# Expert stage of a graph kernel: the router's sum inside the output product, and a new order on ScalarE and VectorE

## Chip, cores and metric

The kernel runs on one core of a Trainium2 chip. The metric is the device time of one launch in microseconds; three timed runs are at hand. The engines are called as in the profile: PE (TensorE; PEld is its weight load), ACT (ScalarE), DVE (VectorE), POOL (GpSimd), SP (the queue that issues loads and stores).

## What is computed

128 graphs of 128 nodes with 512 features go through an attention layer and then through a layer of experts, both with a residual and a layer norm. The changed part is the second layer:

```python
def _L1_gnn_ref(x, adj, router_w, router_b, expert_w, bn_gamma, bn_beta):
    scores = x.mean(axis=1) @ router_w + router_b      # x: output of the first layer
    top1 = jnp.argmax(scores, axis=-1)                 # one of 4 experts for each graph
    W = expert_w[top1]
    support = jnp.einsum('bnh,bhk->bnk', x, W)
    out = jnp.einsum('bnm,bmk->bnk', adj, support)
    # sums of out and out*out over all graphs of an expert -> mean, var
    y = (out - m) * inv * bn_gamma[top1][:, None, :] + bn_beta[top1][:, None, :]
    return jax.nn.relu(y)
```

## The kernel before

Three stages follow each other: attention (to about 2145 us), the expert stage (`expert_phase`, about 2150 to 2703 us), and the batch norm with the last layer norm. Only the expert stage is edited. Each engine runs its own program written out by hand; semaphores alone tie them together. A step t handles one graph. A loop body holds eight steps (two rounds of `UNROLL` = 4), the last eight are written out behind the loop, and two steps ahead of the loop are prepared by hand.

For a graph, `y = (adj x)` is made first, transposed: features on the partitions, nodes along the columns (`y_product`, L668, four matmuls of 129 columns in f32, in two instructions each; the 129th column comes from a column of ones and gives the sum over nodes, the node sum that the router wants). Then `y W` for the chosen expert (`out_product`, L687): both factors are split into a high and a low part of type fp32r, and three passes of four matmuls of 512 columns add up in a bank of PSUM (`ps_o`).

In step t the engines do, in this order:

- PE: `y_product(t+2)`; `out_product(t)`; the register load of the expert of t+1 (`load_expert`, L678); `router_scores(t+2)` (L674): one matmul with a single column of ones as weights, that sums the part scores over the partitions.
- ACT: `y_high(t+2)` (L718, the high part of y from PSUM); then, when DVE has copied the output of t, its square (L736).
- DVE: `y_low(t+2)`: the node sums copied from PSUM (L744) and the low part of y (L746); `part_scores(t+2)`: products of node sums and router weights (L752, both operands in SBUF) and their sum (L757); in the steps with s = 3, one of four, the copy of the last step's output to the ring `kept` (L802), from SBUF to SBUF; the copy of the output bank to `out` (L810), when PE has finished the product; `route(t+2)`: scores (L763), largest (L768), its place (L771), and the expert's number to `expert_row` (L773), each waiting for the one before.
- POOL: adds `out` to the sum of its expert (L835) when the copy is done, and the square to the sum of squares (L839).
- SP: loads x and adj four steps ahead, stores `out` of three steps of four (the fourth stays in `kept`).

The tiles y, node_sum and out have four places, ps_y and ps_o two, part_score and ps_scores one.

Of the kernel before, what the change touches and what calls it, by code (L numbers as in the profile page):

```python
# [18 lines left out]
F32 = mybir.dt.float32  # L19
# [3 lines left out]
ACT = mybir.ActivationFunctionType  # L23
AX_X = mybir.AxisListType.X

P = 128
# [3 lines left out]
UNROLL = 4  # L30
# [521 lines left out]
def expert_phase(nc, io, W_hi, W_lo, w_stage, expert_w_in, ones, expert_row, kept, out_sum, out_sq,  # L552
# [4 lines left out]
    C = D // P  # L557
    HALF = C // 2
    ROUNDS = 2
    with ExitStack() as ctx:  # L560
# [6 lines left out]
        def y_of(s):  # L567

            both = ps_y[s % 2][:, :, 0:HALF * (P + 1)].rearrange("p b (c n) -> p b c n", c=HALF)
            return both[:, :, :, 0:P], both[:, :, :, P:P + 1]  # L570

        def halves_of(ring, s):
            return ring[:, s].rearrange("p (b c n) -> p b c n", b=2, c=HALF)
# [9 lines left out]
        node_sum = sb("node_sum", [P, UNROLL, C])  # L583
        products = sb("products", [P, E, C])
        part_score = sb("part_score", [P, E])
        scores = sb("scores", [1, 8])
# [3 lines left out]
        sq = sb("g_sq", [P, 2, D])  # L590

        ps_y = [ctx.enter_context(nc.psum_tensor(f"ps_y{i}", [P, 2, D], F32)) for i in range(2)]
        ps_scores = ctx.enter_context(nc.psum_tensor("ps_scores", [1, E], F32))
        ps_o = [ctx.enter_context(nc.psum_tensor(f"ps_o{i}", [P, D], F32)) for i in range(2)]

        router_in = sem("router_in")
# [27 lines left out]
        def exists(step, last, ahead):  # L624
            return not last or step + ahead < B
# [32 lines left out]
        @block.tensor  # L658
        def _(pe):
            def y_product(t, s, rnd):  # L660


                pe.wait_ge(x1_in[s], rnd * 16 + 16)
                pe.wait_ge(adj_in[s], rnd * 16 + 16)
                pe.wait_ge(y_lo_done, t + 1)
                for c in range(C):
                    dst = ps_y[s % 2][:, c // HALF, c % HALF * (P + 1):(c % HALF + 1) * (P + 1)]
                    mm = pe.matmul(dst, x1[:, s, c * P:(c + 1) * P], adj_t[:, s, :], start=True, stop=True)  # L668
                mm.then_inc(y_ps, 1)

            def router_scores(t, s):
                pe.wait_ge(part_done, t + 1)
                pe.wait_ge(expert_done, t + 1)
                pe.matmul(ps_scores[:, :], ones[:, 0:1], part_score[:, :],  # L674
                          start=True, stop=True).then_inc(scores_ps, 1)

            def load_expert(t):
                return pe.value_load(expert_row[0:1, bass.ds(t, 1)], min_val=0, max_val=E - 1)  # L678

            def out_product(t, s, e):  # L680
                p = s % 2
                pe.wait_ge(y_lo_done, t + 3)
                pe.wait_ge(out_done, t + 1)
                of_expert = [w[:, bass.ds(e, 1)].rearrange("p a c n -> p (a c) n") for w in (W_hi, W_lo)]
                todo = [(a, w, k) for a, w in passes(y_hi, y_lo, *of_expert) for k in range(C)]
                for m, (a, w, k) in enumerate(todo):
                    mm = pe.matmul(ps_o[p][:, :], a[:, s, k * P:(k + 1) * P], w[:, k, :],  # L687
                                   start=m == 0, stop=m == len(todo) - 1)
                mm.then_inc(out_ps, 1)

            pe.wait_ge(filled, 5)
            pe.wait_ge(router_in, 32)
            for s in range(2):
                y_product(s, s, 0)
                router_scores(s, s)
            pe.wait_ge(e_lo_done, E)

            loaded = []

            def body(t, s, i, last, ends):  # L700
                pe.wait_ge(expert_done, t + 2)
                if exists(t, last, 2):
                    y_product(t + 2, (s + 2) % UNROLL, i + (s + 2) // UNROLL)
                out_product(t, s, loaded.pop() if loaded else load_expert(t))
                if not ends:

                    pe.wait_ge(expert_done, t + 3)
                    loaded.append(load_expert(t + 1))
                if exists(t, last, 2):
                    router_scores(t + 2, (s + 2) % UNROLL)  # L710

            for_steps(pe, body)

        @block.scalar
        def _(act):
            def y_high(t, s):
                act.wait_ge(y_ps, t + 1)
                nc.scalar.activation(halves_of(y_hi, s), y_of(s)[0], ACT.Copy).then_inc(y_hi_done, 1)  # L718

            def cut_weights(e):  # L720
                act.wait_ge(expert_w_in[e], 16)
                nc.scalar.activation(W_hi[:, e], staged[e], ACT.Copy).then_inc(e_hi_done, 1)

            cut_weights(0)
            cut_weights(1)
            for s in range(2):
                y_high(s, s)
            for e in range(2, E):
                cut_weights(e)

            def body(t, s, i, last, ends):
                if exists(t, last, 2):
                    y_high(t + 2, (s + 2) % UNROLL)
                act.wait_ge(out_done, t + 3)
                act.wait_ge(sqsum_done, t + 1)
                nc.scalar.activation(sq[:, s % 2], out[:, s], ACT.Square).then_inc(sq_done, 1)  # L736

            for_steps(act, body)

        @block.vector  # L740
        def _(dve):
            def y_low(t, s):
                dve.wait_ge(y_hi_done, t + 1)
                nc.vector.tensor_copy(node_sum[:, s].rearrange("p (b c n) -> p b c n", b=2, n=1),  # L744
                                      y_of(s)[1]).then_inc(node_sum_done, 1)
                nc.vector.tensor_tensor(halves_of(y_lo, s), y_of(s)[0], halves_of(y_hi, s).bitcast(F32),  # L746
                                        ALU.subtract).then_inc(y_lo_done, 1)

            def part_scores(t, s):

                dve.wait_ge(node_sum_done, t + 1)
                nc.vector.tensor_tensor(products[:, :, :],  # L752
                                        node_sum[:, s, :].unsqueeze(1).to_broadcast([P, E, C]),
                                        router_w[:, :, :].rearrange("p c e -> p e c"),
                                        ALU.mult).then_inc(products_done, 1)
                dve.wait_ge(products_done, t + 1)
                nc.vector.tensor_reduce(part_score[:, :], products[:, :, :], AX_X, ALU.add).then_inc(part_done, 1)  # L757

            def route(t):


                dve.wait_ge(scores_ps, t + 1)
                nc.vector.scalar_tensor_tensor(out=scores[:, 0:E], in0=ps_scores[:, :], scalar=1.0 / P,  # L763
                                               in1=router_b[:, :], op0=ALU.mult,
                                               op1=ALU.add).then_inc(scores_done, 1)
                dve.wait_ge(scores_done, t + 1)
                dve.sem_inc(route_go, 1)
                nc.vector.max(best[:, :], scores[:, :]).then_inc(best_done, 1)  # L768
                dve.wait_ge(best_done, t + 1)
                dve.sem_inc(route_go, 1)  # L770
                nc.vector.max_index(best_at[:, :], best[:, :], scores[:, :]).then_inc(best_at_done, 1)  # L771
                dve.wait_ge(best_at_done, t + 1)
                nc.vector.tensor_copy(expert_row[:, bass.ds(t, 1)], best_at[:, 0:1]).then_inc(expert_done, 1)  # L773
# [13 lines left out]
            dve.wait_ge(filled, 5)  # L787
            dve.wait_ge(router_in, 32)
            for s in range(2):
                y_low(s, s)  # L790
                part_scores(s, s)
                route(s)
            for e in range(2, E):
                rest_of_weights(e)

            def body(t, s, i, last, ends):
                if exists(t, last, 2):
                    y_low(t + 2, (s + 2) % UNROLL)
                    part_scores(t + 2, (s + 2) % UNROLL)
                if is_kept(s - 1):  # L800
                    dve.wait_ge(out_done, t + 2)
                    nc.vector.tensor_copy(kept[:, bass.ds(i, 1), :].rearrange("p a n -> p (a n)"),  # L802
                                          out[:, s - 1]).then_inc(kept_done, 1)
                dve.wait_ge(out_ps, t + 1)
                if is_kept(s):
                    dve.wait_ge(kept_done, i + 1)
                else:
                    dve.wait_ge(out_stored[s], i * 16 + 16)
                dve.wait_ge(sum_done, t + 1)
                nc.vector.tensor_copy(out[:, s], ps_o[s % 2][:, :]).then_inc(out_done, 1)  # L810
                if exists(t, last, 2):
                    route(t + 2)

            for_steps(dve, body)

# [364 lines left out]
```

## Time and profile before

| what | value |
|---|---|
| median of three timed runs | 3113.16 us (3112.61 to 3113.67) |
| span of the profiled execution | 3111.7 us |
| busy over the span: PE, DVE, ACT, POOL | 86%, 76%, 47%, 44% |
| mean granted TensorE clock | 0.929 |

The span goes from the first to the last instruction of one profiled execution; beside it no further time of that execution is given. Busy shares are averages over three stages that differ, so the expert stage has to be read by itself: first by windows, then by waits, then one step on each engine in order of time. In a row of the timeline stand start and duration in us, engine, line and operation, the tile written and those read, the size, and in brackets how long the engine had been idle before it and what ended that.

### The profile page before, as it was taken

The page shows a single profiled execution, that of the slowest core. Times are in us where ns is not written, and L with a number is a line of the kernel's source. Part 1 is how long each engine was busy: PE and PEld are TensorE (multiplying, and loading weights), DVE is VectorE, ACT ScalarE, POOL GpSimd, SP SyncE. Part 2 cuts the span into 40 slices and gives each one's busy share as a digit, 9 for nine tenths or more (in the row PEclk, how much of TensorE's full clock was granted, in tenths as well). Part 3 has the DMA queues.
Part 4 walks back from the last instruction along what each step waited for, and adds up shares of the span by engine and source line. Part 5 has one row for each costly group of instructions (what it writes and reads, how often), then busy time and mean ns, then how long its engine had stood idle before and what let it go on. Part 6 is the DMA issues. An engine that isn't in the chain of part 4 may idle for free. (4 is left out here: it accounts for less than half of the span.)

```text
span 3111.7 us, 78411 instructions
## 1 busy us (share of the span) xinstructions
PE 2667.0 (86%) x22402; PEld 2175.6 (70%) x22403; DVE 2372.4 (76%) x9058; ACT 1474.4 (47%) x5257; POOL 1363.7 (44%) x1168
## 2 busy tenths in 40 slices
PE   8999999999999999999999999996999999910000
PEld 7888888888888888888888888884777777710000
DVE  5777777777777777777777777775777777599998
ACT  4555555555555555555555555553222222212222
POOL 2333333433433333333334333332656665567775
PEclk9999999999999999999999999996999999855555
DMA  4111111111111111111111111112343343458776
GB/s 142 48 48 58 51 47 55 51 47 55 51 53 52 48 58 47 51 55 51 47 55 51 48 57 48 57 38 70 124 131 120 123 131 119 135 172 258 252 247 210
DMA packets 169425, 277.29 MB, mean 89 GB/s; under 512 B 19378, under 2 KB 52146, under 8 KB 168882
## 3 DMA queue, kind: packets, MB, share of 16 engines
q1 hardware_dynamic: 150962, 243.36, 25.0%
q10 hardware_dynamic: 18432, 33.56, 2.8%
q8 instruction: 14, 0.23, 0.0%
q14 instruction: 17, 0.14, 0.0%
HBM read 184.57 MB, written 92.27 MB: 89 GB/s over the span
## 5 line engine op out<-in xcount | busy, mean ns | idle before, releaser
L529 POOL TENSOR_TENSOR probs<-probs,row_scale 128x512 f32<-128x512 f32 x512 | 562.6, 1099 | 1294.2 <-DVE row_scale L418 1281.4
L324 ACT ACTIVATE probs<-neg_s,neg_max 128x128 f32<-128x128 f32 x2048 | 792.8, 390 | 82.0 <-DVE neg_max L394 82.0
L394 DVE CUSTOM_DVE_ANT_0 neg_s<-att_bank,neg_bias 128x128 f32<-128x128 f32 x2048 | 442.6, 286 | 139.1 <-PE att_bank L201 139.0
L324 ACT ACTIVATION_READ_ACCUMULATOR probs<-neg_s,neg_max 128x1 f32 x2048 | 385.2, 188 | 0.0
L352 ACT ACTIVATE probs_t<-att_bank 128x512 f32<-128x512 f32 x256 | 153.0, 598 | 459.8 <-PE att_bank L239 459.8
L403 DVE TENSOR_REDUCE abs_max<-neg_s 128x4 f32<-128x512 f32 x512 | 340.3, 665 | 0.0
L178 PE MATMUL att_bank<-xt_hi,att_w_hi 128*128 128x256 f32 x2048 | 329.5, 284 | 11.2 <-DVE att_w_lo L373 11.2
L460 DVE TENSOR_TENSOR o_lo<-att_bank,o_hi 128x512 fp32r<-128x512 f32 x128 | 88.5, 692 | 318.2 <-ACT o_hi L355 318.2
L178 PE MATMUL att_bank<-xt_lo,att_w_hi 128*128 128x256 f32 x2048 | 330.1, 284 | 0.0
L178 PE MATMUL att_bank<-xt_hi,att_w_lo 128*128 128x256 f32 x2048 | 329.9, 284 | 0.0
L178 PEld LDWEIGHTS att_bank<-xt_hi,att_w_hi 128*128 128x128 f32 x2048 | 291.0, 192 | 20.6 <-issue 10.8
L239 PE MATMUL att_bank<-ident,probs 128*128 128x128 f32 x2048 | 297.6, 278 | 8.2 <-POOL probs L529 8.2
L239 PEld LDWEIGHTS att_bank<-ident,probs 128*128 128x128 f32 x2048 | 239.3, 142 | 69.6 <-issue 33.2
L178 PEld LDWEIGHTS att_bank<-xt_lo,att_w_hi 128*128 128x128 f32 x2048 | 283.4, 193 | 0.0
L178 PEld LDWEIGHTS att_bank<-xt_hi,att_w_lo 128*128 128x128 f32 x2048 | 283.1, 192 | 0.0
L835 POOL TENSOR_TENSOR out_sum<-out_sum,g_out 128x512 f32 x128 | 165.5, 1293 | 228.0 <-DVE g_out L810 227.9
L736 ACT ACTIVATE g_sq<-g_out 128x512 f32<-128x512 f32 x128 | 80.9, 632 | 382.0 <-DVE g_out L810 382.0
L1102 ACT ACTIVATE n_out<-n_z,n_nb,n_rstd 128x512 f32<-128x512 f32 x128 | 104.1, 813 | 301.4 <-POOL n_nb L1092 243.3
L418 DVE SCALAR_TENSOR_TENSOR row_scale<-abs_max,inv_sum 128x4 f32<-128x4 f32 x512 | 185.1, 362 | 23.3
L187 PE MATMUL att_bank<-att_w_lo,xt_hi 128*128 128x512 f32 x512 | 201.3, 435 | 0.0
L247 PE MATMUL att_bank<-probs_t,v_sb 128*32 128x128 f32 x4096 | 192.8, 284 | 0.8 <-DVE probs_t L448 0.8
L187 PE MATMUL att_bank<-att_w_hi,xt_lo 128*128 128x512 f32 x512 | 188.4, 450 | 0.0
(116 smaller groups left out, 5355.4 us busy)
## 6 DMA issues: line engine op xcount, KB each, us to landing
xt_stage<-in_x_t SPq DMA_DIRECT2D x64, 512.0 KB, 3.6
x_nat<-in_x SPq DMA_DIRECT2D x128, 256.0 KB, 2.6
x_scratch<-x SPq DMA_DIRECT2D x128, 256.0 KB, 2.0
g_x<-x_scratch SPq DMA_DIRECT2D x128, 256.0 KB, 2.8
n_x<-x_scratch SPq DMA_DIRECT2D x128, 256.0 KB, 3.5
out_x<-n_out ACTq DMA_DIRECT2D x128, 256.0 KB, 4.1
y_scratch<-g_out SPq DMA_DIRECT2D x96, 256.0 KB, 2.0
n_y<-y_scratch SPq DMA_DIRECT2D x96, 256.0 KB, 3.3
```

The source lines that it names most:

```text
L178: mm = pe.matmul(dst, w[:, which, k, c * P:(c + 1) * P], x[:, par, k, :], start=m == 0, stop=m == len(todo) - 1)
L187: mm = pe.matmul(bank[b][:, :], x[:, par, k, j * P:(j + 1) * P], w[:, V, k, :], start=m == 0, stop=m == len(todo) - 1)
L239: mm = pe.transpose(bank[c][:, r * P:(r + 1) * P], probs[:, h * P:(h + 1) * P], ident[:, :])
L247: mm = pe.matmul(bank[BANK_O][r * HD:(r + 1) * HD, c * P:(c + 1) * P], v_sb[:, s, h * HD:(h + 1) * HD], probs_t[:, h * P:(h + 1) * P], sta ...
L324: nc.scalar.activation(probs[:, h * P:(h + 1) * P], neg_s[:, h * P:(h + 1) * P], ACT.Exp, bias=neg_max[:, h:h + 1], scale=-1.0, accum_out= ...
L352: nc.scalar.activation(probs_t[:, c * D:(c + 1) * D], bank[c][:, :], ACT.Copy).then_inc(pt_odd, 1)
L394: nc.vector.tensor_tensor_reduce(neg_s[:, h * P:(h + 1) * P], bank[r][:, c * P:(c + 1) * P], neg_bias[:, s % 2], 1.0, BIG, ALU.add, ALU.mi ...
L403: nc.vector.tensor_reduce(abs_max[:, heads], neg_s[:, c * D:(c + 1) * D].rearrange("p (h m) -> p h m", h=HC), AX_X, ALU.max, apply_absolut ...
L418: nc.vector.scalar_tensor_tensor(out=row_scale[:, heads], in0=abs_max[:, heads], scalar=0.0, in1=inv_sum[:, heads], op0=ALU.is_gt, op1=ALU ...
L529: nc.gpsimd.tensor_tensor(part, part, by, ALU.mult).then_inc(probs_done, 1)
L835: nc.gpsimd.tensor_tensor(acc, acc, out[:, s], ALU.add).then_inc(sum_done, 1)
L1102: nc.scalar.activation(outs[:, s], z[:, s], ACT.Identity, bias=nb[:, u, k:k + 1], scale=rstd[:, u, k:k + 1]).then_inc(out_done, 1)
```

## The change

The router's matmul takes all 128 columns of ones as weights (so all 128 rows of its result are the same) and is issued behind eight of the twelve matmuls of the output product of step t; before, it came behind the product and the register load. ACT takes the copy of the node sums from DVE and does it ahead of `y_high`. On DVE the order of a step becomes part_scores(t+2), kept copy, y_low(t+2), route(t+2), copy of the output bank.

```diff
-        ps_scores = ctx.enter_context(nc.psum_tensor("ps_scores", [1, E], F32))
+        ps_scores = ctx.enter_context(nc.psum_tensor("ps_scores", [P, E], F32))
...
-                pe.matmul(ps_scores[:, :], ones[:, 0:1], part_score[:, :],
+                pe.matmul(ps_scores[:, :], ones[:, :], part_score[:, :],
                           start=True, stop=True).then_inc(scores_ps, 1)
...
-            def out_product(t, s, e):
+            def out_product(t, s, e, after_two_passes):
...
                 for m, (a, w, k) in enumerate(todo):
+                    if m == 2 * C:
+                        after_two_passes()
...
-                out_product(t, s, loaded.pop() if loaded else load_expert(t))
+
+                def routed():
+                    if exists(t, last, 2):
+                        router_scores(t + 2, (s + 2) % UNROLL)
+
+                out_product(t, s, loaded.pop() if loaded else load_expert(t), routed)
                 if not ends:
 
                     pe.wait_ge(expert_done, t + 3)
                     loaded.append(load_expert(t + 1))
-                if exists(t, last, 2):
-                    router_scores(t + 2, (s + 2) % UNROLL)
...
             def y_high(t, s):
                 act.wait_ge(y_ps, t + 1)
+                nc.scalar.activation(node_sum[:, s].rearrange("p (b c n) -> p b c n", b=2, n=1),
+                                     y_of(s)[1], ACT.Copy).then_inc(node_sum_done, 1)
                 nc.scalar.activation(halves_of(y_hi, s), y_of(s)[0], ACT.Copy).then_inc(y_hi_done, 1)
...
             def y_low(t, s):
                 dve.wait_ge(y_hi_done, t + 1)
-                nc.vector.tensor_copy(node_sum[:, s].rearrange("p (b c n) -> p b c n", b=2, n=1),
-                                      y_of(s)[1]).then_inc(node_sum_done, 1)
...
-                nc.vector.scalar_tensor_tensor(out=scores[:, 0:E], in0=ps_scores[:, :], scalar=1.0 / P,
+                nc.vector.scalar_tensor_tensor(out=scores[:, 0:E], in0=ps_scores[0:1, :], scalar=1.0 / P,
...
             for s in range(2):
+                part_scores(s, s)
                 y_low(s, s)
-                part_scores(s, s)
                 route(s)
...
             def body(t, s, i, last, ends):
                 if exists(t, last, 2):
-                    y_low(t + 2, (s + 2) % UNROLL)
                     part_scores(t + 2, (s + 2) % UNROLL)
                 if is_kept(s - 1):
...
+                if exists(t, last, 2):
+                    y_low(t + 2, (s + 2) % UNROLL)
+                    route(t + 2)
                 dve.wait_ge(out_ps, t + 1)
...
                 nc.vector.tensor_copy(out[:, s], ps_o[s % 2][:, :]).then_inc(out_done, 1)
-                if exists(t, last, 2):
-                    route(t + 2)
```

## Rows read from the trace of the kernel before

**Rows 1.** The page's head: span from first to last instruction.

```profile
span 3111.7 us, 78411 instructions
```

**Rows 2.** Windows: stretch, length, busy us by engine, clock, DMA share, GB/s.

```profile
core 0: us, PE busy (x) PEld busy (x) DVE busy (x) ACT busy (x) POOL busy (x), PEclk, DMA share, GB/s
...
2114.00:2124.00 10.00, 9.00 (x86) 6.19 (x87) 6.95 (x28) 3.19 (x11) 3.96 (x5) 0.66 0.08 28
2200.00:2690.00 490.00, 477.08 (x2574) 370.53 (x2573) 356.30 (x1200) 135.47 (x234) 297.36 (x235) 1.00 0.39 124
```

**Rows 3.** Waits of 2200 to 2690: total us, times, longest.

```profile
PEld ps_scores L674 <- DVE part_score L757: 41.4, 102, 0.4
```

**Rows 4.** Timeline of DVE, first copy and that of step 125.

```profile
2173.27 0.69 DVE L810 COPY g_out<-ps_o 128x512 f32<-128x512 f32 x1 [3.14 <-PE ps_o L687]
...
2696.41 0.69 DVE L810 COPY g_out<-ps_o 128x512 f32<-128x512 f32 x1 [0.33 <-PE ps_o L687]
```

**Rows 5.** Timeline of DVE, one step with a kept copy.

```profile
2416.69 0.69 DVE L810 COPY g_out<-ps_o 128x512 f32<-128x512 f32 x1 [0.68 <-PE ps_o L687]
2417.29 0.14 DVE L763 SCALAR_TENSOR_TENSOR scores<-ps_scores,router_b 1x4 f32<-1x4 f32 x1
...
2418.24 0.14 DVE L773 COPY expert_row<-best_at 1x1 uint32 x1
...
2418.64 0.68 DVE L746 TENSOR_TENSOR y_lo<-ps_y,y_hi 128x512 fp32r<-128x512 f32 x1
2419.24 0.99 DVE L752 TENSOR_TENSOR products<-node_sum,router_w 128x16 f32<-128x16 f32 x1
2420.26 0.17 DVE L757 TENSOR_REDUCE part_score<-products 128x4 f32<-128x16 f32 x1
2420.39 0.43 DVE L802 COPY kept<-g_out 128x512 f32 x1
2420.73 0.69 DVE L810 COPY g_out<-ps_o 128x512 f32<-128x512 f32 x1
```

**Rows 6.** Timeline of POOL, the same step.

```profile
2417.63 1.29 POOL L835 TENSOR_TENSOR out_sum<-out_sum,g_out 128x512 f32 x1 [1.87 <-DVE g_out L810]
2418.88 1.30 POOL L839 TENSOR_TENSOR out_sq<-out_sq,g_sq 128x512 f32 x1
```

**Rows 7.** Timeline of ACT, the same step: the square.

```profile
2417.41 0.64 ACT L736 ACTIVATE g_sq<-g_out 128x512 f32<-128x512 f32 x1 [3.08 <-DVE g_out L810]
```

**Rows 8.** Timeline of PE's weight loads around the same step.

```profile
2415.16 0.89 PEld L687 LDWEIGHTS ps_o<-exp_w_hi,y_lo 128*128 128x128 f32 x4
2416.41 0.09 PEld L674 LDWEIGHTS ps_scores<-part_score,ones 128*1 128x1 f32 x2 [0.37 <-DVE part_score L757]
2416.54 0.97 PEld L668 LDWEIGHTS ps_y<-adj_t,g_x 128*128 128x128 f32 x8
2417.42 0.76 PEld L687 LDWEIGHTS ps_o<-exp_w_hi,y_hi 128*128 128x128 f32 x4
...
2419.16 0.89 PEld L687 LDWEIGHTS ps_o<-exp_w_hi,y_lo 128*128 128x128 f32 x4
```

**Rows 9.** Line L752 over all steps: shortest, median, longest in ns.

```profile
L752 DVE TENSOR_TENSOR products<-node_sum,router_w x128: 176/904/991, 2155.7 to 2695.0; 128x16 f32<-128x16 f32 x128
```

**Rows 10.** Timeline of DVE and of POOL at the attention stage's end.

```profile
2116.00 0.80 DVE L418 SCALAR_TENSOR_TENSOR row_scale<-abs_max,inv_sum 128x4 f32<-128x4 f32 x1
...
2117.78 0.46 DVE L388 TENSOR_SCALAR neg_bias<-adj_nat 128x128 f32<-128x128 f32 x1
...
2115.74 2.41 POOL L529 TENSOR_TENSOR probs<-probs,row_scale 128x512 f32<-128x512 f32 x2
```

**Rows 11.** Instructions of the tile neg_bias: shortest, median, longest in ns.

```profile
L388 DVE TENSOR_SCALAR neg_bias<-adj_nat x128: 207/211/458, 13.5 to 2117.8; 128x128 f32<-128x128 f32 x128
```

**Rows 12.** Timeline of DVE and of POOL at the expert stage's end.

```profile
2700.26 0.43 DVE L802 COPY kept<-g_out 128x512 f32<-128x512 f32 x1
...
2700.40 1.43 POOL L835 TENSOR_TENSOR out_sum<-out_sum,g_out 128x512 f32 x1 [0.57 <-DVE g_out L810]
```

**Rows 13.** Timeline of PE at the attention stage's end.

```profile
2114.28 2.16 PE L239 MATMUL att_bank<-ident,probs 128*128 128x128 f32 x8 [3.79 <-POOL probs L529]
```

## The prediction, made before the change was run

> **What bounds the kernel now.** Start with the span: 3111.7 us [rows 1]. The median of the three timed runs is 3113.16 us, so 1.5 us lie around the span or between runs; I work out a difference inside the span and put it on the median. All that is edited runs in the expert stage. There the table by windows shows PE 97% busy at a granted clock of 1.00 over 490 us, DVE 73%, POOL 61%, ACT 28% [rows 2]. That PE share is flattering, since matmul ends are modelled; the waits view tells more: PE's weight loads stood 41.4 us, 102 times, for the router's part scores [rows 3]. So read one step on each engine. I count steps from one copy of the output bank (DVE, L810) to the next. The first lies at 2173.27 and that of step 125, the last step behind which a route follows, at 2696.41 [rows 4]: 125 intervals in 523.1 us, 4.19 us each.
>
> In the step of [rows 5 to 8] three chains can be followed. On PE: last pass of the output product, 0.37 us of nothing, the router's narrow matmul, y's eight loads (0.88 us to the next group), two passes (1.74 us), last pass [rows 8]. On DVE: copy, route (scores to expert_row), y_low, products, part score, copy [rows 5]. The third is hidden: products has 16 numbers per partition and needs 0.18 us at its shortest, but its median is 0.90 [rows 9]. In rows 5 it ends at 2420.23, and POOL's out_sq, which runs beside it, ends at 2420.18 [rows 6]. It was held until POOL was done. Copy, out_sum, out_sq, products, part score, router thus form a loop over DVE and POOL of 3.8 us, just under PE's 4 us. Before, both fit.
>
> **What the change moves.** Five steps, in the order in which they meet the loop.
>
> 1. The router's sum becomes a full-width matmul behind eight of twelve matmuls. Now it costs PE 0.37 us of gap plus 0.13 us (2416.41 to 2416.54) [rows 8]. Then it has two loads of 128 columns: y's loads come 0.11 us apart (0.88 over eight) and the switch from y to the output product shows no gap [rows 8], so 0.22 us, or 0.4 if nothing overlaps. I take 0.22. PE's own loop becomes 0.22 + last pass 0.76 (as a first pass, it follows short matmuls) + 0.05 + 0.88 + 1.74 = 3.65 us.
>
> 2. ScalarE copies the node sums, ahead of y_high. No row has such a small ACT copy; it lies between 0 and the 0.64 us of the square, an ACT operation of 512 columns [rows 7]. I take 0.2, as it has 4 columns. Its start matters more: ACT's order puts it behind the square of the copy just made, which begins 0.72 us after the copy's start [rows 5, 7]. So the node sums come at 1.36 and are there at 1.6 after the copy's start (2.0 as the late end), and products can start.
>
> 3. Here lies the first cost. POOL's out_sum starts 0.94 us after the copy's start and lasts 1.29, until 2.23 [rows 5, 6]. Products, two operands in SBUF, comes into the middle of it, where it came into the middle of out_sq before. It is held until 2.28 (0.05 behind POOL, as now). That is a cover, too: even ACT's late end costs nothing. Does DVE get in between out_sum and out_sq, which follow without a gap? A small two-operand operation in the attention stage did: L418 began at 2116.00, inside the first of two POOL operations that run from 2115.74 to 2118.15, and was done at 2116.80, about half-way [rows 10]. So 2.28, not 3.5.
>
> 4. VectorE routes ahead of the copy, and y_low comes ahead of the route. The part score starts at 2.31 (2420.26 against 2420.23), the next DVE operation 0.13 later at 2.44 [rows 5]. Y_low: the operation behind it starts 0.60 later, 3.04. Scores to expert_row take 0.95 (2417.29 to 2418.24): 3.99 [rows 5]. Then the copy, between 0.06 later (operations on DVE overlap so, see the kept copy and the copy) and 0.29 (the 0.14 of the operation and as long a wait again): I take 4.18, ends 4.05 and 4.28. PE's side: router at 2.53 (part score ends 2.48), last pass 0.22 + 0.76, and copy 0.64 after the end of the loads (2416.05 to 2416.69) [rows 5, 8]: 4.15. That is a tie, DVE ahead by a hair. An ordinary step goes to 4.18 us: y_low and the route, 1.6 us, stood beside PE's work before and stand on the loop now. The queue behind the copy's place on DVE is what suffers: ACT's square, POOL's sums and the store on SP all wait for that copy, and so does the next products.
>
> 5. One step in four, 31 of the 125, has the kept copy (L802) between part score and y_low; call it the storing step. Before, it came just as POOL had ended and took 0.43 [rows 5]. Now it comes at 2.44, when out_sq is running: 2.19 + 1.30 + 0.05 for having let products in = 3.54. Is a one-operand copy held as well? All kept copies before started clear of POOL, but two rows speak: the SBUF-to-SBUF tensor_scalar of L388 takes 0.21 and took 0.46 once, ending at 2118.24 where POOL's operation ended at 2118.15 [rows 10, 11]; and out_sum started inside a kept copy took 1.43 instead of 1.29 [rows 12]. So I take it as held: it ends 0.31 behind POOL (0.43 less the 0.12 that L388 had done before), 3.85, y_low 0.09 earlier at 3.76, scores 4.36, expert_row 5.31, copy at 5.50 (5.37 to 5.60). Not held: y_low at 2.44 + 0.34 = 2.78, copy at 4.52.
>
> The Trainium skill, "SBUF — State Buffer", section "Who interferes with whom", says that a copy within SBUF can enter a mode that takes the port pair shared with GpSimd, and that whichever starts first keeps it for its whole instruction. By that rule the storing step is 5.50; without it 4.52. It speaks against this change, and no row here shows it of the kept copy itself.
>
> In the two steps ahead of the loop the router no longer waits for y_low: 0 to -2 us, I take -1. The loop's branch on PE and the x and adj loads lie in slack.
>
> Sum: 94 x 4.18 + 31 x 5.50 = 563.4 us against 523.1: +40.3, less 1: +39. 3113.2 + 39 = **3152 us**. Ends: 94 x 4.05 + 31 x 5.37 = 547 gives 3136; 94 x 4.28 + 31 x 5.60 = 576 gives 3165.
>
> **Rivals.**
>
> A. The intended effect: PE is the bound. It decides if products is not held by out_sum. Then products ends at 1.78, 0.5 earlier than above, the copy could start at 3.68, and PE's 3.65 rules, or 4.02 if the 0.37 gap stays at the end of the product. 125 steps at 3.65 to 4.02: 456 to 502, so 3046 to 3092; say 3070, faster. For it: PE does shed 0.3 us a step. Against it: products was 0.18 at its shortest and 0.90 at its median, so POOL holds it; and nothing moves out_sum, which starts at 0.94, ahead of the 1.6 at which products can start.
>
> B. The kept copy is not held: 94 x 4.18 + 31 x 4.52 = 533, +10 - 1: 3122. Against it: [rows 10, 12], both with neighbours, not with the copy.
>
> C. DVE doesn't get in between the two POOL operations: products waits 1.26 us more in every step, after which the kept copy is clear: 94 x 5.44 + 31 x 5.78 = 691, +167: 3280. Against it L418 in [rows 10].
>
> D. PE's register load of the next expert, which ran under the last passes while the queue was full, now starts only when the wait in mid-product is over, and delays y by 0.4 or more; ordinary steps 4.4: 94 x 4.4 + 31 x 5.5 = 584, 3173.
>
> E. TensorE idles 5.50 - 3.65 = 1.85 us in a storing step, and its clock falls from 1.00 [rows 2]. The rows show a fall only behind a longer gap: after 3.79 us of idle [rows 13], in a stretch of a granted clock of 0.66, between the levels of 1.2 and 2.4 GHz [rows 2]. If it fell for good, PE's 3.65 would about double: over 3500.
>
> **How the numbers follow.** Forecast 0.70, A 0.08, B 0.10, C 0.04, D 0.06, E 0.02. About 0.2% (6 us) is what a measurement of this kernel can tell from no change. Faster than that: A, 0.08. Within: half of B, as its +9 us has ends on both sides of 6: 0.05. Slower: 0.87. The range for 8 in 10 takes the forecast's ends, B and D: 3118 to 3176.
>
> **What would show it.** In the changed trace: intervals of L810 of about 4.2, with every fourth 5.5; products again 0.6 to 0.8 long, now ending with out_sum, not out_sq; the kept copy at 1.4 instead of 0.43, ending behind out_sq; the copy starting right behind expert_row, with no wait for PE; PE waiting at the router in mid-product and no 0.37 gap in front of it. I am wrong if the kept copy stays at 0.43 (B), if products is short (A), or if it ends with out_sq (C). If the copy waits for PE at an interval over 4.3, it is D.

## The result and the profile after

The changed kernel takes 3145.32 us (median of four runs) against 3113.41 us of the kernel before in the same comparison: ratio 1.0103, 95% interval 1.0088 to 1.0117, so 32 us slower. The forecast was 3152, in a range of 3118 to 3176. Its profiled execution has a span of 3142.3 us, 30.6 more than before [rows 1].

The windows first: stretch, length, busy us by engine, clock, DMA share, GB/s, as in [rows 2].

```profile
core 0: us, PE busy (x) PEld busy (x) DVE busy (x) ACT busy (x) POOL busy (x), PEclk, DMA share, GB/s
2200.00:2720.00 520.00, 483.79 (x2571) 384.83 (x2571) 367.85 (x1078) 137.78 (x351) 295.45 (x234) 1.00 0.37 117
```

PE is busy 93% of the stretch where it was 97%, at the same clock; POOL fell too, from 61% to 57%. No engine's share rose. Where no engine is busier and the time is longer, the waits have to tell. In the view of waits (engine, line, for whom, us in total, times, longest):

```profile
DVE products L757 <- ACT node_sum L723: 93.2, 117, 0.8
PEld ps_scores L674 <- DVE part_score L762: 83.9, 117, 1.6
```

PE waits for the part score in every step, twice as long in total as before [rows 3]. The view of before, from 2200 to 2690, also had these lines, in which PE waits for nothing that the profile shows ("issue"); the view of after has none such:

```profile
PEld ps_y L668 <- issue: 18.7, 57, 0.7
PE ps_y L668 <- issue: 8.4, 15, 0.6
PEld ps_scores L674 <- issue: 5.5, 15, 0.4
```

The wait of products for the node sums cost nothing, as the next rows show: products is held by POOL well beyond it. One storing step and the start of the next, on DVE in order of time:

```profile
2412.95 0.69 DVE L817 COPY g_out<-ps_o 128x512 f32<-128x512 f32 x1
2414.40 0.83 DVE L757 TENSOR_TENSOR products<-node_sum,router_w 128x16 f32<-128x16 f32 x1 [0.76 <-ACT node_sum L723]
2415.26 0.17 DVE L762 TENSOR_REDUCE part_score<-products 128x4 f32<-128x16 f32 x1
2415.39 1.32 DVE L806 COPY kept<-g_out 128x512 f32 x1
2416.63 0.68 DVE L751 TENSOR_TENSOR y_lo<-ps_y,y_hi 128x512 fp32r<-128x512 f32 x1
2417.23 0.14 DVE L768 SCALAR_TENSOR_TENSOR scores<-ps_scores,router_b 1x4 f32<-1x4 f32 x1
...
2418.18 0.14 DVE L778 COPY expert_row<-best_at 1x1 uint32 x1
2418.32 0.69 DVE L817 COPY g_out<-ps_o 128x512 f32<-128x512 f32 x1
```

And POOL in the same step:

```profile
2413.89 1.29 POOL L840 TENSOR_TENSOR out_sum<-out_sum,g_out 128x512 f32 x1 [1.64 <-DVE g_out L817]
2415.14 1.28 POOL L844 TENSOR_TENSOR out_sq<-out_sq,g_sq 128x512 f32 x1
```

Read the two side by side. Products ends at 2415.23 and out_sum at 2415.18: held, by out_sum now, not by out_sq as in [rows 5, 6]. The kept copy begins inside out_sq, which ends at 2416.42, and ends at 2416.71: 1.32 us where it was 0.43. No bracket of idle time stands at the second copy: DVE does not wait for PE here, it comes straight from expert_row. Over the whole run the kept copies look like this (shortest, median, longest in ns):

```profile
L806 DVE COPY kept<-g_out x32: 426/1320/1372, 2183.4 to 2732.1; 128x512 f32 x30, 128x512 f32<-128x512 f32 x2
```

The intervals from copy to copy repeat with a period of four: 4.22, 4.09, 4.16 and, for the storing step, 5.37 us. From the copy of step 0 (2172.68) to that of step 125 (2728.57) they add up to 555.9 us; before it was 523.1 [rows 4]. Storing steps were 4.04 long before, so 31 x 1.33 = 41 us were lost in them, and the 94 others, 4.23 before on average and 4.14 now, gave 8 back.

On balance all of these 8 us come from one place, the turn of the loop, where one body of eight steps ends and the next begins. Before, every eighth interval took 4.79 us: the router was PE's last work in the loop's body, and behind it PE stood 0.68 us before y. Now the router is inside the product, y follows its last pass after 0.05 us, and the same interval takes 4.22. From before and from after, PE's weight loads at a turn:

```profile
2403.42 0.09 PEld L674 LDWEIGHTS ps_scores<-part_score,ones 128*1 128x1 f32 x2 [0.43 <-DVE part_score L757]
2404.19 0.97 PEld L668 LDWEIGHTS ps_y<-adj_t,g_x 128*128 128x128 f32 x8 [0.68 <-issue]
```

```profile
2415.70 0.77 PEld L689 LDWEIGHTS ps_o<-exp_w_hi,y_lo 128*128 128x128 f32 x4
2416.52 1.09 PEld L668 LDWEIGHTS ps_y<-adj_t,g_x 128*128 128x128 f32 x8
```

The 15 turns went from 4.76 to 4.20 us on average, which is 8.3 us; the other 79 ordinary steps take 4.13 on average in both kernels. **The ordinary step away from the turn did not change; the turn got shorter, and the storing step pays for it several times over.**

### The profile page after: what moved, and what is told of

Its sections match the earlier page's. It is cut to its first block and busy times, and to the rows that moved or that the text cites. A ratio compares the mean times of both kernels' runs of the same rounds, so it can differ in the third digit from the quotient of the medians.

```text
span 3142.3 us, 78411 instructions
## 1 busy us (share of the span) xinstructions
PE 2673.7 (85%) x22402; PEld 2190.6 (70%) x22403; DVE 2384.5 (76%) x8930; ACT 1478.0 (47%) x5385; POOL 1362.7 (43%) x1168
```

## The experiments

My theory: the loss is the kept copy, held by out_sq, on a loop on which y_low and the route now stand as well. The rivals: the kept copy is simply one operation more; the route's new place costs in every step; the hold on products is slack beside PE's passes. All ratios below are to the kernel before, timed on the same chip.

**The kept copy on ScalarE.** On the changed kernel:

```diff
... (VectorE)
-                if is_kept(s - 1):
-                    dve.wait_ge(out_done, t + 2)
-                    nc.vector.tensor_copy(kept[:, bass.ds(i, 1), :]..., out[:, s - 1]).then_inc(kept_done, 1)
... (ScalarE, behind y_high)
+                if is_kept(s - 1):
+                    act.wait_ge(out_done, t + 2)
+                    nc.scalar.activation(kept[:, bass.ds(i, 1), :]..., out[:, s - 1], ACT.Copy).then_inc(kept_done, 1)
```

> The changed kernel with one edit: ScalarE, not VectorE, copies the kept output (behind y_high). Theory 'held copy': the whole loss lies in the storing steps (5.37 us against 4.22, 4.09 and 4.16 of the others in the changed kernel), because the kept copy waits for POOL's out_sq. Taken off VectorE, all steps go to 4.16: 31 x 1.21 = 37 us less than the changed kernel's 3145, so 3108 (3103 to 3114), about 4 us under the kernel before. Rival 'one operation more': the copy costs only its own 0.34 us on VectorE's serial loop, held or not, and the rest of the storing step is something else: 31 x 0.34 = 10, so 3135. Rival 'route': the loss comes from the route ahead of the copy; then 3135 to 3145.

Measured: 3106.5 us, ratio 0.9978 (0.9969 to 0.9988). Storing steps fell from 5.37 to 4.09, the others stayed (4.25, 4.09, 4.16). So the storing step's excess is the kept copy on VectorE, and at 39 us it is almost four times what one more operation of 0.34 in 31 steps would cost. This run takes the copy and its hold off VectorE together; the last run below leaves the copy there and takes away its hold. ScalarE's copy takes 0.63 us in time that it had to spare.

**Products with one operand in SBUF.** On the changed kernel, the node sums lie in a free PSUM bank:

```diff
-        node_sum = sb("node_sum", [P, UNROLL, C])
+        node_sum = ctx.enter_context(nc.psum_tensor("ps_node_sum", [P, UNROLL, C], F32))
```

> The changed kernel with one edit: the node sums lie in a free PSUM bank instead of SBUF, so products has one operand in SBUF instead of two. Theory 'held products': products (0.76 us) waits for out_sum; with one SBUF operand it takes 0.18 and ends 0.57 earlier. Then the router is ready at 2.2 us behind the copy's start (two passes done), the copy comes at 3.7 to 3.85; in storing steps the kept copy comes while out_sum runs and gets in behind it, 4.15 to 4.3. 94 x 3.78 + 31 x 4.2 = 486 against 556: 3145 - 70 = 3075 (3065 to 3090). Rival 'slack': the hold on products stands beside PE's passes and the route sets the step; then the steps stay at 4.1 to 4.2 and the time at 3135 to 3145.

Measured: 3077.2 us, ratio 0.9883 (0.9868 to 0.9898). The line of products over the run:

```profile
L757 DVE TENSOR_TENSOR products<-ps_node_sum,router_w x128: 175/178/183, 2153.9 to 2658.5; 128x16 f32<-128x16 f32 x128
```

It never takes longer than 0.18 us, beside POOL or not, where its median was 0.76. Intervals: 3.82, 3.74, 3.92, 4.15. The hold on products was on the path, not slack. The kept copy is still held in this kernel, but by out_sum, that it meets earlier, and then POOL is the one that waits. DVE and POOL in a storing step:

```profile
2416.51 0.17 DVE L762 TENSOR_REDUCE part_score<-products 128x4 f32<-128x16 f32 x1
2416.64 0.75 DVE L806 COPY kept<-g_out 128x512 f32 x1
```

```profile
2415.80 1.31 POOL L840 TENSOR_TENSOR out_sum<-out_sum,g_out 128x512 f32 x1 [1.37 <-DVE g_out L817]
2417.05 1.48 POOL L844 TENSOR_TENSOR out_sq<-out_sq,g_sq 128x512 f32 x1
```

Out_sum ends at 2417.11, the copy at 2417.39, and out_sq takes 1.48 instead of 1.29. The profile starts it at 2417.05, but the copy got through first.

**Both edits together.**

> The changed kernel with both edits: node sums in a PSUM bank and the kept copy on ScalarE. With the PSUM edit alone the intervals are 3.82, 3.74, 3.92 and 4.15, and PE's router matmuls come 3.90 us apart with no wait that the profile names. Theory 'PE's stream': PE itself now needs 3.90 a step, so the storing step's 4.15 was made up for by its neighbours, and taking the kept copy off VectorE gives nothing: 3074 to 3079, all intervals near 3.9. Rival 'VectorE still sets storing steps': 31 x 0.33 = 10 us less, 3067.

Measured: 3076.7 us, ratio 0.9886 (0.9870 to 0.9903): nothing beyond the PSUM edit alone. The intervals change (4.07, 3.74, 4.00, 3.82), but four of them add up to 15.63 us in both kernels, 3.91 a step. PE's weight loads show why:

```profile
2406.51 0.42 PEld L674 LDWEIGHTS ps_scores<-part_score,ones 128*128 128x128 f32 x2
2406.86 0.77 PEld L689 LDWEIGHTS ps_o<-exp_w_hi,y_lo 128*128 128x128 f32 x4
2407.68 1.09 PEld L668 LDWEIGHTS ps_y<-adj_t,g_x 128*128 128x128 f32 x8
2408.68 0.76 PEld L689 LDWEIGHTS ps_o<-exp_w_hi,y_hi 128*128 128x128 f32 x4
2409.49 0.88 PEld L689 LDWEIGHTS ps_o<-exp_w_lo,y_hi 128*128 128x128 f32 x4
2410.41 0.42 PEld L674 LDWEIGHTS ps_scores<-part_score,ones 128*128 128x128 f32 x2
```

No bracket stands anywhere, and the waits of 2200 to 2650 name no wait of PE in either kernel: PE waits for nobody and needs 3.90 us from router to router. These two kernels beat both the changed kernel and the one before; PE's stream is their floor.

**The full-width router alone, on the kernel before** (`ps_scores` gets its 128 rows as in the change, and the scores read the first).

```diff
-                pe.matmul(ps_scores[:, :], ones[:, 0:1], part_score[:, :],
+                pe.matmul(ps_scores[:, :], ones[:, :], part_score[:, :],
```

> The kernel before with one edit of the change: the router's matmul takes all 128 columns of ones, still behind the output product. Theory 'both fit': in the kernel before PE's gap of 0.37 us ahead of the router stands beside its wait for the part score (102 waits), so its loss helps in few steps and two wider weight loads cost 0.1 us: 3108 to 3118, no change. The gap itself should fall where the part score is early. Rival 'PE bound': PE sets the step before; 0.3 us less in each of 125 steps give 3076.

Measured: 3113.4 us, ratio 1.0000 (0.9991 to 1.0009). The gap does fall where the part score is early; of PE's weight loads:

```profile
2406.51 0.89 PEld L687 LDWEIGHTS ps_o<-exp_w_hi,y_lo 128*128 128x128 f32 x4
2407.44 0.42 PEld L674 LDWEIGHTS ps_scores<-part_score,ones 128*128 128x128 f32 x2
...
2410.43 0.89 PEld L687 LDWEIGHTS ps_o<-exp_w_hi,y_lo 128*128 128x128 f32 x4
2411.84 0.30 PEld L674 LDWEIGHTS ps_scores<-part_score,ones 128*128 128x128 f32 x2 [0.53 <-DVE part_score L757]
```

In the first pair the loads end at 2407.40 and the router follows 0.04 us later. In the kernel before, it is 0.37 where nothing is waited for:

```profile
2406.92 0.89 PEld L687 LDWEIGHTS ps_o<-exp_w_hi,y_lo 128*128 128x128 f32 x4
2408.18 0.09 PEld L674 LDWEIGHTS ps_scores<-part_score,ones 128*1 128x1 f32 x2 [0.37 <-issue]
```

The 0.37 of [rows 8] is this gap as well, though the profile names the part score there, which had ended at 2416.01, ahead of the loads' end at 2416.05. In every other step of before the part score was 0.38 us late (the median), and there the gap cost nothing: the 41.4 us of [rows 3] are part gap, part true wait. In the second pair above, the step behind the first, PE waits 0.53 for the part score: what one step gains the next one waits. The 0.37 goes with the one column of weights, since with all 128 it is 0.04; why one column costs it, no run shows. The Trainium skill, "TensorEngine Tiling (Array Packing)", section "Key Properties", says that a change of tiling mode drains the engine; whether one column of weights is such a change, the section does not say. At the turn of the loop the interval stays 4.79 in this run.

**PE's part alone, on the kernel before**: full width, and behind eight of twelve matmuls; the orders of ScalarE and VectorE as before (diff: the lines of PE in the change).

> The kernel before with PE's part of the change alone: full-width router matmul behind eight of twelve matmuls; VectorE's and ScalarE's order as before. Theory: where y_low and the route come ahead of products, products is held by out_sq until 3.54 us behind the copy's start, the router comes at 3.8, and the last pass of the product waits for it: copy at 3.8 + 0.34 + 0.77 + 0.64 = 5.5 us. 125 x 5.5 = 688 against 523: 3113 + 165 = 3278 (3255 to 3290). Rival 'the place on PE is free, the orders of the other engines are what costs': 3077 to 3113.

Measured: 3253.5 us, ratio 1.0450 (1.0432 to 1.0467), intervals of 5.2 and 5.4. PE's weight loads in one step:

```profile
2409.70 0.88 PEld L689 LDWEIGHTS ps_o<-exp_w_lo,y_hi 128*128 128x128 f32 x4
2412.24 0.30 PEld L674 LDWEIGHTS ps_scores<-part_score,ones 128*128 128x128 f32 x2 [1.66 <-DVE part_score L762]
```

The router in mid-product waits 1.66 us for products, that out_sq holds, and the last pass waits behind it. DVE, POOL and PE around it:

```profile
2411.11 0.88 DVE L757 TENSOR_TENSOR products<-node_sum,router_w 128x16 f32<-128x16 f32 x1
2413.69 0.69 DVE L815 COPY g_out<-ps_o 128x512 f32<-128x512 f32 x1 [1.50 <-PE ps_o L689]
```

```profile
2410.68 1.27 POOL L844 TENSOR_TENSOR out_sq<-out_sq,g_sq 128x512 f32 x1
```

```profile
2412.46 0.77 PEld L689 LDWEIGHTS ps_o<-exp_w_hi,y_lo 128*128 128x128 f32 x4
```

Products ends at 2411.99, 0.04 behind out_sq. So the new place only pays with products brought forward; where the other parts are missing it costs 140 us. The measured time lies just under the range that I gave, and my 3278 was 25 too high: I let the copy follow the end of the loads by 0.64 us, and here it follows by 0.46 (2413.23 to 2413.69), which makes some 22 us over 125 steps. At the turn of the loop the interval is 5.40, as every second one is, and not longer: with PE's part alone the turn costs nothing, and in the run of the full-width router alone, with the router still behind the product, it did.

**The route behind the copy again, on the changed kernel.**

```diff
                     y_low(t + 2, (s + 2) % UNROLL)
-                    route(t + 2)
...
                 nc.vector.tensor_copy(out[:, s], ps_o[s % 2][:, :]).then_inc(out_done, 1)
+                if exists(t, last, 2):
+                    route(t + 2)
```

> The changed kernel with one part undone: VectorE routes behind the copy of the output bank again. My step 4 took the ordinary step as a tie of PE (4.15) and VectorE (4.18); so ordinary steps stay at 4.1 to 4.15, since the copy then waits for PE. In storing steps the copy no longer stands behind the route's 1.1 us: kept copy to 3.8, y_low to 4.4, copy at 4.4 instead of 5.37, 31 x 0.97 = 30 us: 3115 (3108 to 3122). Rival 'held copy alone': the storing step's length is the hold, wherever the route is: 3140 to 3145. Rival 'route sets all steps': ordinary steps fall to 3.7 as well: 3070.

Measured: 3107.9 us, ratio 0.9979 (0.9969 to 0.9988); intervals 4.16, 4.00, 4.17 and 4.29. I had expected 3108 to 3122 and 4.4 in the storing step: it gained a little more. Its kept copy on DVE is held just as long:

```profile
2415.55 1.32 DVE L806 COPY kept<-g_out 128x512 f32 x1
2416.80 0.68 DVE L751 TENSOR_TENSOR y_lo<-ps_y,y_hi 128x512 fp32r<-128x512 f32 x1
2417.40 0.68 DVE L816 COPY g_out<-ps_o 128x512 f32<-128x512 f32 x1
```

PE's last pass in the same step:

```profile
2415.87 0.77 PEld L689 LDWEIGHTS ps_o<-exp_w_hi,y_lo 128*128 128x128 f32 x4
```

So the hold alone isn't the loss, nor is the route alone: with the route behind the copy, most of the hold stands beside PE's last pass, whose loads end at 2416.64; at the 0.46 to 0.64 us seen elsewhere, PE's product would have let the copy start at 2417.10 to 2417.28, and it starts at 2417.40. The storing step is long because both lie on DVE ahead of the copy. Undoing either brings 37 to 39 us. The ordinary steps hardly moved, 4.10 on average against 4.14: there the route on VectorE and PE's own chain are about equally long.

**The kept copy ahead of products, on the changed kernel** (the three lines of the kept copy moved up, ahead of `part_scores`).

> The changed kernel with the kept copy moved ahead of products on VectorE, into the 0.84 us in which VectorE waits for the node sums. Theory 'whoever starts first holds the other': the kept copy starts about 0.1 us ahead of out_sum, takes its own 0.43 us, out_sum ends 0.1 to 0.3 later and products with it; storing steps 4.25 to 4.45 instead of 5.37: 3108 + 31 x 0.2 = 3114 (3109 to 3120), and out_sum is longer than 1.29 in these steps. Rival 'any kept copy on VectorE beside POOL is held': out_sum gets in first, the copy takes 1.4 us, products comes behind out_sq: storing steps over 5.3 and 3145.

Measured: 3111.5 us, ratio 0.9994 (0.9984 to 1.0003); storing steps 4.26. DVE and POOL:

```profile
2413.72 0.69 DVE L817 COPY g_out<-ps_o 128x512 f32<-128x512 f32 x1
2414.56 0.43 DVE L804 COPY kept<-g_out 128x512 f32 x1
2415.17 1.00 DVE L757 TENSOR_TENSOR products<-node_sum,router_w 128x16 f32<-128x16 f32 x1 [0.18 <-ACT node_sum L723]
```

```profile
2414.67 1.47 POOL L840 TENSOR_TENSOR out_sum<-out_sum,g_out 128x512 f32 x1 [1.62 <-DVE g_out L817]
```

The same copy, begun 0.1 us ahead of POOL's operation, takes its own 0.43 us, and out_sum pays 0.18. The copy is still on VectorE, so nearly all of the storing step's excess, 1.11 of 1.28 us, was the hold and not the operation. Who starts first decides. The Trainium skill says so, "SBUF — State Buffer", section "Who interferes with whom", and here it is seen in both directions.

The price can be read off the rows. The one that starts later takes longer by the overlap less some 0.14 us. In the changed kernel the kept copy starts 1.03 us before out_sq's end and takes 0.89 more than its 0.43; here out_sum starts 0.32 before the copy's end and takes 0.18 more than its 1.29. Products follows the same sum in every one of the 125 steps, before and after (0.12 to 0.15 less than the overlap), as long as both its operands are in SBUF.

## Why the prediction was right, and where a term was off

- **Step 1, the router.** The gap ahead of it is gone, as forecast, and behind a wait its loads make room after 0.21 us (2415.49 to 2415.70). But PE's own loop is 3.90 us, not 3.65, so PE shed 0.1 of its 4 us and not the 0.3 that rival A counts: without a wait the router takes 0.35 (2406.51 to 2406.86), since behind 512-column matmuls its two loads come 0.23 apart, and y's eight take 1.00 instead of 0.88 for the same reason. Rival A's 3046 to 3092 should have read 3077 at best. The mechanism that I gave for its condition was right: the PSUM edit frees products, and 3077 came out.
- **Step 2, ScalarE's copy.** 0.16 us, 0.2 assumed; products starts 1.44 to 1.54 behind the copy, 1.6 assumed. Hidden by the hold, as said.
- **Step 3, the hold by out_sum.** Products ends 2.28 behind the copy, 2.28 forecast. DVE got in between out_sum and out_sq in all 125 steps (products ends 0.03 to 0.06 behind out_sum), so rival C fell.
- **Step 4, the ordinary step.** 4.14 on average against 4.18; DVE comes straight from expert_row, mostly 0.13 to 0.28 behind its start, 0.19 assumed. That y_low and the route are on the loop is shown for the storing step by the run with the route behind the copy. For the ordinary step that run shows what the forecast called a tie: with the route off the loop it still takes 4.10, so y_low and the route are not by themselves its price. The loop's branch, which the forecast put into slack, did cost the kernel before 0.55 us at each turn; that did the number no harm, since 4.18 was built without a branch and the kernel before entered with its measured 523.1 us.
- **Step 5, the storing step.** 5.37 (5.36 on average) against 5.50, at the lower end. The kept copy ends 0.29 behind POOL, 0.31 assumed; out_sq ended 0.07 earlier than assumed (1.28 us, not made longer by products), and the copy followed expert_row 0.05 more closely. Rival B fell: 1.32 us, not 0.43.
- **Ahead of the loop.** The first copy came 0.6 us earlier, 1 assumed.
- **The sum.** +32.8 us for the 125 intervals, forecast +40.3; the 94 ordinary steps took 389.7 us, 3.3 less than forecast, and the 31 storing ones 166.2, 4.3 less. The span grew by 30.6 only, as the first copy came 0.6 earlier and what follows step 125 was 1.6 shorter, for which the forecast had no term. So the forecast was 7 us too high by sizes; the rows bear out the mechanism, with the ordinary step as the tie that was forecast. Rivals D and E left no trace: y follows the last pass without a gap, and the clock stayed at 1.00 through waits of up to 1.6 us.

## What to carry to other kernels

An operation that two engines hold each other up over has a price that depends on when it starts, so reordering an engine's list moves the price with it: look at what the other engine runs at the new moment. Before an operation is brought ahead of the one that everybody waits for, add up what stands on that engine between two of those, holds included. A small operand moved from SBUF to PSUM, or a copy given to ScalarE, can take an operation out of the quarrel altogether.

## What the runs showed that I had not expected

Weight loads behind a 512-column matmul: the first two loads of short matmuls come 0.23 us apart, then 0.11 (router 0.42 for two loads when it follows at once, 0.30 when PE had waited). Interleaving short matmuls with long ones therefore costs PE some 0.25 us a step here. The router's place makes no difference to that: behind the product, without a wait, it is 2407.44 to 2411.32 from the router to the end of the last loads in the run of the full-width router alone, 3.88 us, and 0.04 more where the next router follows at once. Also, two kernels with different intervals (4.15 at most in one, 4.07 in the other) had the same time, since PE's queue of work evened them out; only the sum over a period tells.
